# Early-fusion block: row transposes moved from TensorE to DMA, token products three sequences ahead

## The edit

Rows are no longer transposed by TensorE: SyncE issues transposing DMAs from the normalised rows `v` (two for each sequence, of 128x512 float16) and `v2` (one for each feed-forward step, of 128x1536) straight into `xt` and `xt2`, and the PSUM buffers and copies of these transposes are gone. Token products are made three sequences ahead into two PSUM banks each; the sums go directly into `h`, where text rows and leftover tokens are loaded in a few larger DMAs, and the staging tile `hs` is gone. From sequence 16 on, scores alternate between two banks. The c rows are prepared in a first group and a rest. The preparation of the feed-forward weights and the normalisations of its first four steps, before in the last nine slots, are spread over slots 3 to 28; expert weights are loaded in parts from slot 8 on. The first layer has four PSUM banks and `g` buffers for three, its first step begins within the last slots, and the class experts have banks of their own. Cut to its core:

```diff
-ONE, HI, HALF, HI2, LO2, LO1, VW = 1, 2, 194, 258, 322, 386, 514
+ONE, HI, HALF, LO2, HI2, LO1, VW = 1, 2, 194, 258, 322, 386, 514
+XW = 288
...
-LOOPED = NB - 14
-CC_SLOT = LOOPED
-LN_SLOT = NB - 9
-PEAK_SLOT = LN_SLOT - 1
+LEAD = 3
+ONE_BANK = 16
+CC_SLOT = NB - 14
+PEAK_SLOT = 7
...
-        hs = sb("hs", [128, 4, 2, D], F32, actx)
...
-        ps_a, ps_b, ps_left = bank[0], [bank[1], bank[7]], bank[5]
+        ps_a, ps_b, ps_s, ps_o, ps_oc = [bank[0], bank[2]], [bank[1], bank[7]], [bank[3], bank[6]], bank[4], bank[5]
...
-        ps_f1 = [bank[2], bank[6], bank[7]]
+        ps_f1 = [bank[1], bank[7], bank[0], bank[2]]
...
+            def load_text(k, first, last):
+
+                for odd in range(2):
+                    p = slice(HB * (1 - odd) + NL, HB * (2 - odd))
+                    eng.dma_start(h[p, 2 * (first + odd) + 1:2 * last:4, :],
+                                  txtb[first + odd:last:2].rearrange("n r d -> r n d")).then_inc(ld_txt[k], 16)
+
...
+            for odd in range(2):
+                p = slice(HB * (1 - odd), HB * (1 - odd) + NL)
+                eng.dma_start(h[p, 2 * (2 + odd) + 1:2 * NB:4, :],
+                              left[2 + odd:NB:2].rearrange("n r d -> r n d")).then_inc(ld_left, 16)
+
+            def turn(n):
+
+                b = n % 2
+                if not valid(n, NB):
+                    return
+                eng.wait_ge(vhi_ready, 3 * (n + 1))
+                eng.wait_ge(vlo_ready, 2 * (n + 1))
+                if after(n, 2):
+                    eng.wait_ge(qk_done, n - 1)
+                for a in range(2):
+                    eng.dma_start_transpose(xt[:, b, :, 128 * a:128 * a + 128],
+                                            v[:, n % 4, a, HI:VW]).then_inc(xt_there[b], 16)
...
+            mid_slot = {-2: load_rest_c, -1: lambda: load_text(1, 4, 12), 0: lambda: load_weights(0),
+                        1: lambda: load_weights(1), 4: lambda: load_text(2, 12, NB), 14: load_class_biases}
+            mid_slot.update({8 + 2 * a: lambda a=a: load_aout(a) for a in range(3)})
+            mid_slot.update({15 + 2 * a: lambda a=a: load_aout(a) for a in range(3, NATOM)})
+            mid_slot.update({16 + 2 * a: lambda a=a: load_ain1(a) for a in range(NATOM)})
+
+            def turn2(s):
+
+                b = s % 2
+                if not valid(s, last_step):
+                    return
+                n, m = tiles(s)
+                eng.wait_ge(v2hi_ready, s + 1)
+                eng.wait_ge(v2lo_ready, 2 * (s + 1))
+                if after(s, 2):
+                    eng.wait_ge(f1_done, (s - 1) * KH)
+                eng.dma_start_transpose(xt2[:, b, 0:3 * n, :],
+                                        v2[:, b, 0:n, :].rearrange("p k w -> p (k w)")).then_inc(xt2_there[b], 16)
+
+            def slot(i):
+                if valid(i + 7, NB):
+
+                    eng.wait_ge(toka_done, i + 4)
+                    eng.dma_start(xa_sb[:, (i + 3) % 4], xa[i + 7]).then_inc(ld_xa[(i + 3) % 4], 16)
+                p = -(-(i + 3) // 2) if i < 0 else (i + 3) // 2
+                if (i == -3 or i == -2 or i > 0 and i % 2) and valid(p + 2, NP):
+
                     eng.wait_ge(tokb_done, p + 1)
                     eng.dma_start(xb_sb[:, p % 2], xb[p + 2]).then_inc(ld_xb[p % 2], 16)
+                turn(i + 2)
+                if i in mid_slot:
+                    mid_slot[i]()
+                if i in (13, 17):
+                    turn2((i - 13) // 4)
+                if i >= 0:
+                    eng.wait_ge(oc_kept, i + 1)
+                    eng.dma_start(attn_c[i * MC:(i + 1) * MC].rearrange("p r d -> (p r) d"),
+                                  ac[:, i % 2, :]).then_inc(st_ac[i % 2], 16)
...
-            def turn(c):
-
-                n, b = c, c % 4
-                if not valid(n, NB):
-                    return
-                eng.wait_ge(vhi_ready, 3 * (n + 1))
-                eng.wait_ge(vlo_ready, 2 * (n + 1))
-                if n == 0:
-                    eng.wait_ge(c_kept, 2)
-                if after(n, 1):
-                    eng.wait_ge(xt_ready, 2 * n)
-                for a in range(2):
-                    for k, src in enumerate(split_columns(v[:, b, a, :])):
-                        mm = eng.transpose(ps_t[a][:, k, :], src, ident[:, :])
-                mm.then_inc(t_done, 1)
...
-                    turn_c()
-                if c == PEAK_SLOT:
+                    tokens_a(0)
+                    tokens_b(0, 0, KP)
+                    return
+                if i == -2:
+                    tokens_a(1)
+                    turn_c(0, 1)
+                    tokens_b(1, 0, KP)
+                    return
+                if i == -1:
+                    tokens_a(2)
+                    tokens_a(3)
+                    scores(0)
+                    return
+                if i > 0:
+                    tokens_a(i + 3)
+                if i == 0:
+                    tokens_b(2, 0, KP)
+                elif i % 2 == 0:
+                    tokens_b((i + 4) // 2, 0, KP // 2)
+                elif i > 1:
+                    tokens_b((i + 3) // 2, KP // 2, KP)
+                if i in (4, 5):
+                    turn_c(2 * i - 7, 2 * i - 5)
+                if i == PEAK_SLOT:
                     turn_peaks()
-                turn(c + 1)
-                if c % 2 and not (c == -1):
-                    tokens_b((c + 3) // 2)
-                values(c)
-                scores(c + 1)
-                if c == PEAK_SLOT:
+                if i < NB - 3:
+                    values(i)
+                    scores(i + 1)
+                if i == NB - 3:
+                    scores(i + 1)
+                    values(i)
+                    for q in range(3):
+                        first_layer(0, q)
+                if i == NB - 2:
+                    scores(i + 1)
+                    values(i)
+                    first_layer(0, 3)
+                if i == NB - 1:
+                    values(i)
+                if i == PEAK_SLOT:
                     spread_peaks()
...
-                for k in range(n):
-                    for j, src in enumerate((v2[0:m, b, k, 0:128], v2[0:m, b, k, FLO1:FW], v2[0:m, b, k, 128:FLO1])):
-                        mm = eng.transpose(ps_t2[k // 2][:, k % 2, j, 0:m], src, ident[0:m, 0:m])
-                    if k % 2 or k == n - 1:
-                        mm.then_inc(t2_done, 1)
...
-            def keep_columns_b(c):
-                n, b = c, c % 2
-                if not valid(n, NB):
-                    return
-                eng.wait_ge(t_done, n + 1)
-                if after(n, 2):
-                    eng.wait_ge(qk_done, n - 1)
-                eng.copy(xt[:, b, :, 128:256], ps_t[1][:, :, :]).then_inc(xt_ready, 1)
...
+            mid_slot = {2: lambda: high_c(1), 9: lambda: scale_weights(0), 10: lambda: high_weights(0),
+                        11: lambda: scale_weights(1), 12: lambda: high_rows(0), 13: lambda: high_weights(1),
+                        14: lambda: scale_weights(2), 15: lambda: high_weights(2), 16: lambda: scale_weights(3),
+                        17: lambda: high_rows(1), 18: lambda: high_weights(3), 21: lambda: high_rows(2),
+                        25: lambda: high_rows(3)}
+
+            def slot(i):
+                if i == -3:
+                    high_c(0)
+                high_parts(i + 2)
+                if i in mid_slot:
+                    mid_slot[i]()
+                if i < NB - 3:
+                    keep_last_rows(i)
+                    exponents(i + 1)
+                else:
+                    exponents(i + 1)
+                    keep_last_rows(i)
...
+            mid_slot = {1: own_masks, 3: split_c, 9: lambda: scale_rows(0), 11: lambda: low_weights(0),
+                        13: lambda: low_rows(0), 14: lambda: scale_rows(1), 15: lambda: low_weights(1),
+                        16: lambda: low_weights(2), 17: lambda: low_rows(1), 18: lambda: scale_rows(2),
+                        19: lambda: low_weights(3), 21: lambda: low_rows(2), 22: lambda: scale_rows(3),
+                        23: lambda: bias_rows(0), 24: lambda: bias_rows(1), 25: lambda: low_rows(3),
+                        27: lambda: bias_rows(2), 28: lambda: bias_rows(3)}
+
+            def slot(i):
+                if i == -3:
+                    scale_c(0)
+                columns_c(i + 2)
+                low_parts(i + 2)
+                if i == 1:
+                    scale_c(1)
+                if i in mid_slot:
+                    mid_slot[i]()
+                scales(i + 3)
...
+            def first_tile(n):
+
                 if not valid(n, NB):
                     return
+                eng.wait_ge(toka_done, n + 1)
+                eng.tensor_tensor(h[:, 2 * n, :], ps_a[n % 2][:, 0:D], btok_sb[:, :], ALU.add).then_inc(ha_ready, 1)
+                eng.wait_ge(ha_ready, n + 1)
+                eng.bn_stats(st[:, n % 2, 0, :], h[:, 2 * n, :]).then_inc(stat_done, 1)
+
```

(194 more changed lines are left out.)

734 lines of the change are left out of this document (294 added, 440 removed).

## The computation

```python
h = tok(x, W, b)                              # (32, 196, 768) patches @ W.T + b
h = concat([h, txt], axis=1)                  # (32, 273, 192)
y = layernorm(h)
s = y @ y.T / sqrt(192), causal               # per sequence
h = h + softmax(s) @ y
z = layernorm(h)
patch = gelu(z[:, 6:] @ fc1.T + b1) @ fc2.T + b2     # hidden 768
cls = routed experts on z[:, :6]              # 5 atoms, 2 routes for each of 6 classes
h = h + concat([cls, patch], axis=1)
```

## Where the time went without the edit

| what | value |
|---|---|
| median of 3 runs (lowest to highest) | 492.83 us (488.46 to 493.75) |
| profiled execution: its time, span | 488.95 us, 487.1 us |
| busy in the span: PE, DVE, ACT, POOL | 448.8, 323.7, 263.7, 176.7 us |
| 40 to 190 us (attention): PE, DVE, ACT busy of 150 us | 138.84, 100.09, 73.95 us |
| 470 to 487.1 us (tail): PE busy of 17.1 us | 11.42 us |

### Its profile

One profiled execution on the slowest core, in us unless ns is written; L12 is line 12 of the kernel. 1 busy time (PEld: TensorE's weight loads), 2 busy tenths in 40 slices (PEclk: granted clock), 3 DMA queues, 4 the chain that ended last, 5 costly groups with the idle time before them and its releaser, 6 DMA issues.

```text
span 487.1 us, 10974 instructions
## 1 busy us (share of the span) xinstructions
PE 448.8 (92%) x4154; PEld 373.7 (77%) x4154; DVE 323.7 (66%) x928; ACT 263.7 (54%) x523; POOL 176.7 (36%) x283
## 2 busy tenths in 40 slices
PE   7598999999999988977989999999999999998995
PEld 7488888888898877864657968867977777776775
DVE  0767666666665678876779855763667777788552
ACT  1244444444444466447865674674377766645670
POOL 2423333333333236677153513322333334435100
PEclk9999999999999999999999989999999999999998
DMA  7653333433333322000398100000000000000001
GB/s 251 227 188 90 110 114 109 114 118 106 111 111 101 107 84 72 9 11 6 87 241 299 70 1 32 34 2 34 34 2 34 34 33 34 34 34 34 32 28 54
DMA packets 16931, 39.31 MB, mean 81 GB/s; under 512 B 2781, under 2 KB 7393, under 8 KB 16559
## 3 DMA queue, kind: packets, MB, share of 16 engines
q1 hardware_dynamic: 16879, 38.62, 25.3%
HBM read 30.66 MB, written 7.94 MB: 79 GB/s over the span
## 4 chain that ended last, share of the span: by engine, by line
PE 52%; issue 2%; ACT 0%; DVE 0%; ACTq 0%; DVEq 0%
PE bank L720 7%; PE bank L722 7%; PE bank L721 7%; PE bank L695 5%; PE bank L696 5%; PE bank L697 5%; PE bank L699 5%; PE bank L698 5%; PE bank L671 2%; PE bank L774 2%; PE bank L757 1%; PE bank L755 1%; PE bank L561 0%; DVE x L1197 0%; PE bank L544 0%
## 5 line engine op out<-in xcount | busy, mean ns | idle before, releaser
L1364 DVE SCALAR_TENSOR_TENSOR glo<-g,up,ghi 128x512 f16<-128x512 f32 (+2 forms) x108 | 83.3, 779 | 53.8 <-ACT ghi L900 53.7
L891 ACT ACTIVATE g<-bank,b_sb,down 128x512 f32<-128x512 f32 (+2 forms) x108 | 80.9, 752 | 60.5 <-PE bank L699 53.5
L720 PE MATMUL bank<-w2hi,ghi 128*128 128x192 f16 (+2 forms) x414 | 101.9, 246 | 0.0
L721 PE MATMUL bank<-w2lo,ghi 128*128 128x192 f16 (+2 forms) x414 | 101.8, 246 | 0.0
L722 PE MATMUL bank<-w2hi,glo 128*128 128x192 f16 (+2 forms) x414 | 101.8, 246 | 0.0
L900 ACT ACTIVATE ghi<-g,up 128x512 f16<-128x512 f32 (+2 forms) x108 | 75.1, 698 | 0.0
L488 PE MATMUL bank<-wtok_sb,xa_sb 128*128 128x192 f32 x384 | 69.4, 331 | 2.0 <-DVE hs L1153 2.0
L849 ACT CAST v<-x 128x384 f16<-128x384 f32 x32 | 16.4, 512 | 89.2 <-DVE x L1197 89.2
L488 PEld LDWEIGHTS bank<-wtok_sb,xa_sb 128*128 128x128 f32 x384 | 61.7, 190 | 2.3 <-issue 2.3
L1039 POOL TENSOR_TENSOR v<-x,v 128x512 f16<-128x512 f32 (+2 forms) x18 | 20.5, 1136 | 84.8 <-ACT v L883 84.8
L561 PE MATMUL bank<-v,pp 128*128 128x193 f16 x160 | 37.1, 247 | 8.3 <-issue 6.5
(11 more groups left out here) (196 smaller groups left out, 1045.1 us busy)
## 6 DMA issues: line engine op xcount, KB each, us to landing
xa_sb<-in_xa SPq DMA_DIRECT2D x32, 384.0 KB, 3.2
xb_sb<-in_xb SPq DMA_DIRECT2D x16, 384.0 KB, 3.1
out_ab<-h SPq DMA_DIRECT2D x16, 384.0 KB
ain_sb<-in_ain SPq DMA_DIRECT2D x2, 1440.0 KB, 12.6
aout_sb<-in_aout SPq DMA_DIRECT2D x1, 2880.0 KB, 20.7
hs<-in_txtb SPq DMA_DIRECT2D x32, 45.0 KB
attn_c<-ac SPq DMA_DIRECT2D x32, 25.6 KB
w1st<-in_fc SPq DMA_DIRECT2D x1, 768.0 KB, 5.9
```

Of the source, the lines that this page charges most:

```text
L720: eng.matmul(out, hi, w2hi[:, q, :], start=(q == 0), stop=False)
L721: eng.matmul(out, hi, w2lo[:, q, :], start=False, stop=False)
L891: eng.activation(g32[:, q % 3, 0:N], ps_f1[q % 3][:, 0:N], ACT.Gelu, bias=b1_sb[:, q:q + 1], scale=down[:, 0:1]).then_inc(gelu_done, 1)
L1364: eng.scalar_tensor_tensor(glo[:, c % 2, q, 0:N], g32[:, q % 3, 0:N], up[:, 3:4], ghi[:, c % 2, q, 0:N], ALU.mult, ALU.subtract).then_inc( ...
```

## Expected

TensorE was taken to set the pace in attention and to be nearly always busy in feed-forward. Savings of 25 + 11 + 5 = 41 us, kept as 36, gave a forecast of 457 us, between 438 and 496.

## Measured

Change in run time: -9.4%.

The kernel with the change takes 446.39 us, median of 4 runs (444.11 to 447.73), against 492.64 us; the ratio is 0.906, 95% interval 0.900 to 0.912. The profiled execution's span is 444.9 us. The spans of the two profiled executions differ by 487.1 - 444.9 = 42.2 us, less than the 46.3 us of the medians, since the one of the kernel before was among its fastest (488.95 us); what follows from traces is a share of these 42.2 us.

The account below looks back on a forecast made before the run.

Parts of the forecast that it names:

- Attention, 25 us: Attention stage: removing transposes and the waits beside them from TensorE shortens a slot by 0.8 us, 25 us over 32 slots.
- the 0.78 of the sum: Attention slot: transposes and waiting of 0.70 and 0.86 us, together 1.56 us for two slots, so about 0.8 us each.
- Feed-forward, 11 us: Feed-forward steps: TensorE is busy 197 of 200 us; twelve transposes hold it 0.66 us, so about 11 us go over 16 steps.
- Preparation, 5 us: At 190 to 230 us, weight preparation and first normalisations leave TensorE idle 8 us; spreading them should give back about 5.
- The discount of 5 us: Whole kernel: of 41 us only 36 were kept, since VectorE and SyncE carry more small work in each slot.
- the sum of 41 us: Whole kernel: savings of 25 us in attention, 11 in feed-forward and 5 from spread preparation, before the cut to 36.
- The start, taken at nothing: Start of the kernel: no saving was counted, as for the tail, because the waits there remain.
- The way to a slower kernel: Attention: transposing DMAs take 10 us or more to land, slots 7 us instead of 6.1, ending near 506 us; slower: 0.20.

## Afterwards

### Why the prediction was right, and which step of it was not

**Main cause.** The kernel went from 492.64 to 446.39 us, 46.3 us (42.2 us between the two profiled executions). The largest part is the new order of the attention stage: with the whole change but the attention transposes left on TensorE the kernel took 454.19 us, and the stretch from first to last scores (from the first scores matmul of sequence 0 to that of sequence 31) fell from 198.7 to 178.7 us. Rows are finished earlier (there 4.65 us ahead of their transposes, before 0.11 us), so TensorE does not wait for them, and half of a token product for second tiles stands ahead of the values in every slot, where a whole one stood in every second. The new order is told here with all that came with it, such as the larger loads and the spread preparation. The stretch behind the last scores, whose transposes are by DMA there too, gives 14.1 us. The attention DMA adds the last 7.8 us; no execution with it took more than 447.73 us, none of the run without it less than 452.44. What each part of the new order gives by itself was not tried, but for the preparation, below.

**Attention, 25 us forecast for taking transposes and waits off TensorE.** The stretch from first to last scores fell by 26.8 us, but it also holds the slots from which the preparation was moved, forecast at another 5 us, so 26.8 stands against 30. The step that failed is the reason behind the 25, that the change takes transposes and waits off because the DMA replaces the transposes. With the attention DMA alone in the kernel before, the time rose by 14.4 us to 507.37 us: the waits were not tied to the transposes. In the trace before, the wait ahead of them ended 0.11 us after the rows' low parts, the one ahead of the values 0.10 us after the probabilities. A DMA, which needs 2.4 us or more to land, makes late rows worse. The order takes off these waits (6.09 to 5.60 us in the slots compared), the DMA then the transposes (5.60 to 5.09 us).

The saving in these slots was 1.00 us and not the 0.78 of the sum, which counted the gaps from the modelled ends of the token matmuls; such an end lies 0.17 us behind the start of the transposes (102.27 against 102.10 us). But the slot compared is one in which the kernel after does not wait. Over the first 23 intervals from scores to scores, ahead of the old place of the preparation, the mean saving was 0.60 us (143.4 to 129.5 us in all), in part because the scores waited 5.6 us there for late transposes; the last eight intervals, with the preparation gone, gave 12.9 us (55.3 to 42.4). So the mean saving that the sum asked of a slot did not come, and the last slots made up for most of it. The 7.8 us that the DMA brings are net of the 11.7 us of waits for late transposes.

**Feed-forward, 11 us.** Right: a step fell from 13.09 to 12.41 us, 0.68 against 0.66 forecast, 10.9 us over 16 steps. The stretch behind the last scores shrank by 14.1 us, of which 4.0 us is first-layer work that moved ahead of it. With as many transposes put back on TensorE, read by nobody, the step was 13.08 us again.

**Preparation, 5 us.** Near: with it put back into the last slots the kernel took 453.97 us, 7.6 us more than with the change (6.6 us in the traces, 3.8 of them between the first and the last scores).

**The discount of 5 us** for small work on VectorE and SyncE made the forecast worse: the sum of 41 us before it is nearer to the measured 46.3. VectorE went from 100.1 to 118.8 us of busy time between 40 and 190 us, and no wait of TensorE there is put down to VectorE (0.9 us have no releaser in the profile). TensorE did wait 8.8 us there for transposing DMAs, which SyncE issues.

**The start, taken at nothing** because its waits would remain, became 1.3 us shorter although 4.0 us of token products moved into it. With moved work counted where it was before, the traces give 5.3 us at the start, 26.8 between first and last scores and 10.1 behind them, against 0, 30 and 11 in the sum. That the sum of 41 us comes so near to the 42.2 us of the traces is therefore in part luck.

**The way to a slower kernel**, transposes that take 10 us or more to land, did not come: those of the attention stage landed in 4.0 us in the median and 6.6 us at most. They ended a wait of the scores seven times. The longest but one (2.8 us, scores at 64.37 us) was for two that took 5.1 and 5.7 us to land, with two text loads of 450 KB and two token loads issued in the 4.5 us before them; that these loads slowed them was not tried. The number it gave, 506 us, nearly came up when the DMA was put into the old order (507.37 us), but that is chance: there the rows were late and the DMA not slow, with 2.5 us to landing in the median. With the change itself but rows normalised at the slot's end the kernel took 515.71 us, with 31.2 us of waits for the DMA; in that run late rows also held up the exponentials, and the same matmuls took 22.2 us longer at a lower granted clock (0.91 against 0.99 in the attention stage), so it is no measure of the DMA alone.

The Trainium skill, "DMA: Bandwidth & Descriptors", in its section "Rules for kernel authors", advises to issue a DMA early and to wait on its semaphore late, so that its fixed cost overlaps with compute. The runs here agree: the same two transposes for each sequence cost 14.4 us with rows that came late and gained 7.8 us with rows that came early; in the first of these runs the clock fell too, so not all of the 14.4 us is waiting.

### What to carry to other kernels

Moving a transpose from a busy engine to a DMA trades engine time for latency, so first see whether its input is ready a DMA's landing earlier than now; if not, change the order first, and time the order by itself. A wait next to an instruction in the timeline need not belong to that instruction: follow what released it. Look at the granted clock too where an engine waits much: with rows normalised late, 22 of the 73 us lost in the trace were not waits but longer matmuls at a lower clock. Where one engine is busy throughout, as TensorE in these feed-forward steps, time taken off it counts in full (0.68 us of 0.66), and where it still waits for something, only in part: of 14 us of transposes put back into the attention stage, 7.1 us showed in the time.

### What the runs showed of the hardware

A transposing DMA of 128x512 float16 holds SyncE's queue for about 1.25 us (2.5 us for the two), a token load of three times the bytes for 0.3 to 0.6 us. It goes in small packets: between the kernel with and the kernel without the 64 attention transposes lie 80,061 - 45,245 = 34,816 packets and 8.4 MB, 544 packets of about 241 bytes for each transpose. By the share of the engines' span (55.9% of 444.9 against 37.6% of 453.5 us) each transpose added 1.2 us of all 16 engines, an estimate that also counts what it slowed in other transfers; in the kernel before with the DMA alone the same count gives 0.7 us.

The granted TensorE clock fell in the class experts' stretch, in both kernels, with TensorE busy throughout. The windows after (us, busy us of TensorE, its weight loads, VectorE, ScalarE and GpSimd, granted clock, DMA share, GB/s):

```profile
234.00:245.00 11.00, 11.00 (x101) 8.65 (x99) 9.22 (x26) 7.84 (x12) 5.67 (x5) 1.00 0.84 125
245.00:256.00 11.00, 11.00 (x57) 8.13 (x57) 3.66 (x20) 4.53 (x15) 2.94 (x4) 0.69 0.39 72
```

The mean of 0.69 lies between the levels of 1.2 and 2.4 GHz; before, the like stretch at 276 to 288 us had 0.86. How much of the gain this took back was not tried. With rows normalised at the slot's end the clock fell in the attention stage, there behind a wait; in the second stretch it stood at the lower level:

```profile
76.00:80.00 4.00, 0.00 (x1) 0.00 (x0) 3.16 (x10) 0.70 (x3) 0.12 (x1) 0.85 1.50 218
80.00:84.00 4.00, 2.51 (x14) 2.13 (x15) 0.00 (x0) 0.75 (x4) 2.01 (x5) 0.50 0.51 144
```
